# A pick of its own for each of the last two batches, a fourth z buffer and re-ordered engine streams

## What was changed

The batches are put into groups (0, 1), (2, 3), (4, 5), (6), (7) for losses and argmin, so there are five loss products and five argmins in place of four. The split z gets a fourth buffer; the relu outputs keep three. The space comes from laying the last batch's buffers over weights that are no longer used. A new semaphore, `base_ok`, counts the base products, and `z_hi` waits for it before it writes a buffer again. The lists of ScalarE, VectorE, GpSimd and TensorE are re-ordered.

```diff
-    DEEP = 3
+    DEEP = 4
+    groups = [(b, b + 1) for b in range(0, B - 2, 2)] + [(B - 2,), (B - 1,)]
+    group_of = {b: (g, r) for g, members in enumerate(groups) for r, b in enumerate(members)}
+    HD = 3
...
-        v_last = sb("v_last", [P, QT, D])
-        p_last = sb("p_last", [P, SC])
-        z_last = sb("z_last", [P, KD, S])
-        d_last = sb("d_last", [P, KD, 2, R])
+        v_last = wkT_sb
+        z_last = wqT_sb
+        p_last = mc_f[:, :, :].rearrange("p k n -> p (k n)")[:, 0:SC]
+        d_last = wqc[:, 0, :].rearrange("p (k a r) -> p k a r", k=KD, a=2)
...
             def z_hi(b):
                 if b >= DEEP:
                     act.wait_ge(q["h_ready"], b - DEEP + 1)
+                    act.wait_ge(q["base_ok"], b - DEEP + 1)
...
             def losses(g):
-                pe.wait_ge(q["z_sq"], KD * (2 * g + 2))
-                pe.wait_ge(q["z_hi"], KD * (2 * g + 2))
+                b0, b1 = groups[g][0], groups[g][-1]
+                pe.wait_ge(q["z_sq"], KD * (b1 + 1))
+                pe.wait_ge(q["z_hi"], KD * (b1 + 1))
...
-                    last = mm(l_ps[g], pooled[:, 2 * g:2 * g + 2, j], tabs[j // KD][:, j % KD, :], ...)
+                    last = mm(l_ps[g], pooled[:, b0:b1 + 1, j], tabs[j // KD][:, j % KD, :], ...)
```

More of the change, by code:

```diff
@@ L128, in xattn_ffn_program @@
         pooled = sb("pooled", [P, B, 2 * KD])
-        nloss = sb("nloss", [2, B // 2, E])
-        best = sb("best", [2, B // 2, 8])
-        pick = sb("pick", [2, B // 2, 8], u32)
+        nloss = sb("nloss", [2, len(groups), E])
+        best = sb("best", [2, len(groups), 8])
+        pick = sb("pick", [2, len(groups), 8], u32)
         dsel = sb("dsel", [P, 2, 2, KD, 2, R], f32r)
-        h_f = sb("h_f", [P, DEEP, S])
-        ha = sb("ha", [P, DEEP, S], f32r)
-        hb = sb("hb", [P, DEEP, S], f32r)
+        h_f = sb("h_f", [P, HD, S])
+        ha = sb("ha", [P, HD, S], f32r)
+        hb = sb("hb", [P, HD, S], f32r)
         ps_t, ps_v, ps_s, ps_o, ps_z, ps_h = [pb(n) for n in ("ps_t", "ps_v", "ps_s", "ps_o", "ps_z", "ps_h")]
@@ L146, in xattn_ffn_program @@
         h_ps = [ps_h[:, 0:S]] * (B - 1) + [ps_z[:, 0:S]]
-        l_ps = [ps_h[0:2, S:S + E]] * (B // 2 - 1) + [ps_z[0:2, S:S + E]]
+        l_ps = [ps_h[0:len(g), S:S + E] for g in groups[:-1]] + [ps_z[0:1, S:S + E]]
         y_ps = [[ps_y[b % 2][:, t * D:(t + 1) * D] for t in range(QT)] for b in range(B)]
@@ L170, in xattn_ffn_program @@
                  "s_ready max_ok nmax_ok exp_ok pt_ready pt_hi pt_lo o_ready rinv_ok x2_ok st2_ok mom2_ok "
-                 "var2_ok negm_ok rs2_ok z_ok z_ready z_hi z_sq z_lo l_ready nloss_ok best_ok pick_ok dsel_ok "
+                 "var2_ok negm_ok rs2_ok z_ok z_ready z_hi z_sq z_lo l_ready nloss_ok best_ok pick_ok dsel_ok base_ok "
                  "h_ready h_hi relu_ok hb_ok h_lo y_ready fin_ok").split()
@@ L321, in _ @@
             x_lo(2)
+            rstd1(2)
             rstd2(0)
+            x_lo(3)
             normalize(0)
-            rstd1(2)
-            x_lo(3)
             c_lo(3)
+            x_lo(4)
+            x_lo(5)
+            rstd2(1)
             rstd1(3)
-            wb_lo()
-            x_lo(4)
-            rstd2(1)
             normalize(1)
-            rstd2(2)
-            x_lo(5)
-            normalize(2)
             c_lo(4)
             rstd1(4)
+            wb_lo()
+            rstd2(2)
+            c_lo(5)
+            normalize(2)
             rstd1(5)
-            c_lo(5)
-            rstd1(6)
-            c_lo(6)
             x_lo(6)
+            x_lo(7)
             rstd2(3)
             normalize(3)
-            x_lo(7)
+            c_lo(6)
+            rstd1(6)
+            c_lo(7)
             rstd2(4)
@@ L348, in _ @@
             normalize(5)
-            c_lo(7)
             rstd1(7)
@@ L401, in chosen @@
             def chosen(b):
-                act.wait_ge(q["pick_ok"], b // 2 + 1)
-                return act.value_load(pick[b % 2:b % 2 + 1, b // 2, 0:1], min_val=0, max_val=E - 1)
+                act.wait_ge(q["pick_ok"], group_of[b][0] + 1)
+                return act.value_load(pick[group_of[b][1]:group_of[b][1] + 1, group_of[b][0], 0:1], min_val=0, max_val=E - 1)
             def select_down(b, e):
@@ L423, in relu @@
                 act.wait_ge(q["h_ready"], b + 1)
-                if b >= DEEP:
-                    act.wait_ge(q["h_lo"], b - DEEP + 1)
-                    act.wait_ge(q["y_ready"], b - DEEP + 1)
+                if b >= HD:
+                    act.wait_ge(q["h_lo"], b - HD + 1)
+                    act.wait_ge(q["y_ready"], b - HD + 1)
                 bias = bd_sb[:, bass.ds(e, 1)]
-                a.activation(ha[:, b % DEEP, :], h_ps[b], ACT.Relu, bias=bias).then_inc(q["h_hi"], 1)
-                a.activation(h_f[R:2 * R, b % DEEP, :], h_ps[b][R:2 * R, :], ACT.Relu,
+                a.activation(ha[:, b % HD, :], h_ps[b], ACT.Relu, bias=bias).then_inc(q["h_hi"], 1)
+                a.activation(h_f[R:2 * R, b % HD, :], h_ps[b][R:2 * R, :], ACT.Relu,
                              bias=bd_sb[R:2 * R, bass.ds(e, 1)]).then_inc(q["relu_ok"], 1)
-                a.activation(hb[0:R, b % DEEP, :], h_ps[b][0:R, :], ACT.Relu,
+                a.activation(hb[0:R, b % HD, :], h_ps[b][0:R, :], ACT.Relu,
                              bias=bd_sb[0:R, bass.ds(e, 1)]).then_inc(q["hb_ok"], 1)
@@ L486, in _ @@
             c_hi(2)
+            x_hi(2)
             v_hi(1)
-            x_hi(2)
+            split_base_weights()
             exps(1)
@@ L491, in _ @@
             pt_hi(1)
+            x_hi(3)
             t_hi(2)
-            split_base_weights()
-            x_hi(3)
+            split_down_weights()
+            x_hi(4)
             c_hi(3)
-            x_hi(4)
             u_hi(0)
+            t_hi(3)
             exps(2)
+            x_hi(5)
+            pt_hi(2)
+            z_hi(0)
+            z_squares(0)
             c_hi(4)
[L500 to L503, removed]
+            t_hi(4)
@@ L504, in _ @@
             v_hi(3)
-            x_hi(5)
-            z_squares(0)
+            exps(3)
             z_hi(1)
-            exps(3)
+            u_hi(1)
+            pt_hi(3)
+            u_hi(2)
             z_squares(1)
-            t_hi(4)
-            pt_hi(3)
-            z_hi(2)
-            u_hi(1)
-            u_hi(2)
-            x_hi(6)
-            z_squares(2)
[L517 to L534, removed]
+            x_hi(6)
+            v_hi(4)
+            c_hi(5)
+            c_hi(6)
+            x_hi(7)
+            exps(4)
+            e0 = chosen(0)
+            t_hi(5)
+            pt_hi(4)
+            select_down(0, e0)
@@ L535, in _ @@
+            e1 = chosen(1)
+            z_hi(2)
+            u_hi(3)
+            select_down(1, e1)
+            v_hi(5)
+            relu(0, e0)
+            exps(5)
+            z_squares(2)
             pt_hi(5)
             t_hi(6)
+            c_hi(7)
+            z_hi(3)
+            relu(1, e1)
+            z_squares(3)
+            exps(6)
+            pt_hi(6)
+            v_hi(6)
             e2 = chosen(2)
             select_down(2, e2)
-            exps(6)
-            c_hi(7)
+            e3 = chosen(3)
@@ L541, in _ @@
+            t_hi(7)
+            select_down(3, e3)
             z_hi(4)
[L542 to L545, removed]
+            relu(2, e2)
             z_squares(4)
-            t_hi(7)
-            relu(2, e2)
+            exps(7)
+            v_hi(7)
             z_hi(5)
+            pt_hi(7)
             relu(3, e3)
             z_squares(5)
-            exps(7)
-            v_hi(7)
-            pt_hi(7)
+            z_hi(6)
             e4 = chosen(4)
@@ L559, in _ @@
             relu(4, e4)
-            z_hi(6)
-            relu(5, e5)
             z_squares(6)
             z_hi(7)
+            relu(5, e5)
             z_squares(7)
@@ L598, in argmin @@
                     dve.wait_ge(q["lossc_ok"], 1)
-                v.tensor_tensor(nloss[:, g, :], l_ps[g], loss_c[:, :], ALU.add).then_inc(q["nloss_ok"], 1)
+                n = len(groups[g])
+                v.tensor_tensor(nloss[0:n, g, :], l_ps[g], loss_c[0:n, :], ALU.add).then_inc(q["nloss_ok"], 1)
                 dve.wait_ge(q["nloss_ok"], g + 1)
-                v.max(best[:, g, :], nloss[:, g, :]).then_inc(q["best_ok"], 1)
+                v.max(best[0:n, g, :], nloss[0:n, g, :]).then_inc(q["best_ok"], 1)
                 dve.wait_ge(q["best_ok"], g + 1)
-                v.max_index(pick[:, g, :], best[:, g, :], nloss[:, g, :]).then_inc(q["pick_ok"], 1)
+                v.max_index(pick[0:n, g, :], best[0:n, g, :], nloss[0:n, g, :]).then_inc(q["pick_ok"], 1)
             def row_max(b):
@@ L661, in h_lo @@
                 dve.wait_ge(q["h_hi"], b + 1)
-                sub_lo(ha[R:2 * R, b % DEEP, :], h_f[R:2 * R, b % DEEP, :], ha[R:2 * R, b % DEEP, :], q["h_lo"])
+                sub_lo(ha[R:2 * R, b % HD, :], h_f[R:2 * R, b % HD, :], ha[R:2 * R, b % HD, :], q["h_lo"])
             def inverse_sums(b):
```

(181 more changed lines are left out.)

## The program it belongs to

```python
x = x + xattn(layernorm(x), ctx, ctx, w_q, w_k, w_v, causal)
z = layernorm(x)                                  # (8, 256, 256)
base = z @ base_W.T + base_b
m1, m2 = z.mean(axis=1), (z * z).mean(axis=1)     # over the tokens of a batch
losses = (m2 @ inv_var.T - 2 * m1 @ (mu * inv_var).T + sum(mu * mu * inv_var)) / D
idx = argmin(losses over the 8 experts)           # one expert for each batch
h = relu(z @ down_W[idx] + down_b[idx])           # 256 -> 64
y = (h @ up_W[idx] + up_b[idx]) @ conv_W[idx].T + conv_b[idx]
out = x + base + y
```

## Where the time went without the edit

| | before |
|---|---|
| time, median of 3 runs | 96.84 us (96.8 to 97.56) |
| the profiled execution's own time | 96.84 us |
| its span in the trace | 95.1 us |
| PE busy | 86.6 us (91%), 640 matmuls |
| DVE busy | 68.4 us (72%) |
| ACT busy | 63.6 us (67%) |
| POOL busy | 48.4 us (51%) |
| mean granted TensorE clock | 0.99 |

### One profiled run, no edit

One profiled execution on the slowest core, in us unless ns is written; L12 is line 12 of the kernel. 1 busy time (PEld: TensorE's weight loads), 2 busy tenths in 40 slices (PEclk: granted clock), 3 DMA queues, 4 the chain that ended last, 5 costly groups with the idle time before them and its releaser, 6 DMA issues. The chain is left out here.

```text
span 95.1 us, 2171 instructions
## 1 busy us (share of the span) xinstructions
PE 86.6 (91%) x640; PEld 76.0 (80%) x640; DVE 68.4 (72%) x217; ACT 63.6 (67%) x183; POOL 48.4 (51%) x79
## 2 busy tenths in 40 slices
PE   4999899999998999799999988999997999979940
PEld 1378688998868997399999978999996998969720
DVE  4524757797999799989866878669989388713270
ACT  3226466537965776997999498298989737964830
POOL 7506920858869989980589943504933604000000
PEclk9999999999999999999999999999999999999996
DMA  2999999999999600000000270003200110330306
GB/s 38 318 319 368 360 344 354 354 377 355 350 348 350 210 4 0 10 0 0 0 0 10 62 159 0 3 0 110 94 26 0 47 63 0 117 110 0 110 3 218
DMA packets 12858, 13.29 MB, mean 140 GB/s; under 512 B 1096, under 2 KB 12400, under 8 KB 12784
## 3 DMA queue, kind: packets, MB, share of 16 engines
q1 hardware_dynamic: 12560, 12.91, 43.0%
q10 hardware_dynamic: 288, 0.26, 0.8%
HBM read 10.53 MB, written 2.10 MB: 133 GB/s over the span
## 5 line engine op out<-in xcount | busy, mean ns | idle before, releaser
L582 DVE BATCH_NORM_STATS2 stats<-x_sb 128x6 f32<-128x256 f32 x30 | 11.2, 413 | 1.2 <-DMA x_sb<-in_x 1.2
L247 POOL TENSOR_TENSOR cs<-cT_sb,cs 128x512 fp32r<-128x512 f32 x6 | 7.7, 1290 | 7.9 <-ACT cs L360 7.9
L857 PE MATMUL ps_t<-xs,mc 128*128 128x256 f32 x84 | 11.4, 285 | 0.3 <-DVE xs L578 0.3
L857 PEld LDWEIGHTS ps_t<-xs,mc 128*128 128x128 f32 x84 | 10.4, 189 | 0.7 <-DVE xs L578 0.7
L857 PE MATMUL ps_y<-wbs,zs 128*128 128x256 f32 x72 | 9.7, 281 | 0.0
L857 PE MATMUL ps_v<-wvs,cs 128*128 128x256 f32 x72 | 9.7, 283 | 0.0
L673 DVE SCALAR_TENSOR_TENSOR x_sb<-ps_o,rinv,x_sb 128x256 f32<-128x256 f32 x15 | 6.6, 480 | 4.0 <-PE ps_o L857 3.9
L272 POOL TENSOR_SCALAR var<-mom 128x2 f32<-128x2 f32 x8 | 1.8, 220 | 14.7 <-DVE mom L585 11.1
L857 PEld LDWEIGHTS ps_v<-wvs,cs 128*128 128x128 f32 x72 | 9.0, 188 | 0.0
L857 PE MATMUL ps_o<-vs,pts 128*128 128x256 f32 x63 | 8.8, 285 | 0.0
L857 PEld LDWEIGHTS ps_y<-wbs,zs 128*128 128x128 f32 x72 | 8.8, 188 | 0.0
(11 more groups left out here) (155 smaller groups left out, 227.8 us busy)
## 6 DMA issues: line engine op xcount, KB each, us to landing
xT_sb<-in_xT SPq DMA_DIRECT2D x8, 256.0 KB, 6.9
cT_sb<-in_ctxT SPq DMA_DIRECT2D x8, 256.0 KB, 7.1
x_sb<-in_x SPq DMA_DIRECT2D x8, 256.0 KB, 7.1
cw_sb<-in_conv_wT SPq DMA_DIRECT2D x4, 512.0 KB, 6.3
out<-x_sb SPq DMA_DIRECT2D x7, 256.0 KB, 2.1
up_sb<-in_up_aug SPq DMA_DIRECT2D x2, 260.0 KB, 4.7
dw_sb<-in_down_w SPq DMA_DIRECT2D x1, 512.0 KB, 7.2
ua<-ua SPq DMA_DIRECT2D x1, 512.0 KB, 4.2
```

The lines of the kernel that those rows point to most:

```text
L247: g.tensor_tensor(lo, src, raw(hi), ALU.subtract).then_inc(done, 1)
L582: v.bn_stats(stats[:, b % 2, t, :], src[:, b, t, :]).then_inc(st_ok, 1)
L857: return t.matmul(dst, lhsT, rhs, start=start, stop=stop, skip_group_check=True)
```

## On the chip

The edit saved 4.4% of the run time.

| | before | after |
|---|---|---|
| time, median (lowest to highest) | 97.06 us (96.8 to 97.56), 4 runs | 93.12 us (92.33 to 93.66), 4 runs |
| ratio after / before | | 0.9564, interval 0.9504 to 0.9624 |
| the profiled execution's own time | 96.84 us | 92.92 us |
| its span | 95.1 us | 91.1 us |

A forecast was written before the change was run, and what follows sets the result against it. The prediction took TensorE to bound the kernel, with gains only from its idle time or the tail. It counted 0.8 us for the tail and 0.4 for the body: 96.84 - 1.2 = 95.6 us, range 93.8 to 97.3.

The forecast's parts named there:

- That TensorE bounds the kernel: Whole kernel: TensorE is busy 86.56 of 95.10 us, so the change can only fill its idle time or shorten the tail.
- the term for the body: TensorE before the tail: new order and fourth z buffer fill part of some 3.5 us idle, counted as 0.4 us.
- cannot give back more than its idle: TensorE's gain is limited to its idle time: 0.52 + 0.61 = 1.13 us in the tail, some 3.5 us in the body.
- The tail term: Last two batches: batch 6's own pick lets batch 7's selection start about 0.6 to 1.0 us earlier, counted as 0.8 us.
- the 0.61 us of idle before the last expert: TensorE's tail: idle before the last batch's expert, counted with 0.52 us before the loss product as time to win back.
- The strongest way to the other side: Reordered engines meet operands not there yet; each of several chains adds tenths of TensorE idle: about 98 us; slower chance 0.19.

## Afterwards

### Why the prediction failed

**The main cause of the measured 3.9 us is the new order of the lists together with the fourth z buffer; neither gives anything without the other.** Measured: the new lists with three buffers and without the own picks, ratio to the kernel before 1.0045 (1.0 to 1.0089); the fourth buffer on the old lists, 1.003 (0.9978 to 1.0083); both together without the own picks, 0.9498 (0.9418 to 0.9579), the whole gain. The order takes the waits out of TensorE's body, and the buffer lets two base products (those of batches 2 and 3) stand late enough to fill TensorE while ScalarE splits z. With three buffers the same order makes ScalarE wait 2.31 and 3.25 us for these two products, which gives all of it back.

- *That TensorE bounds the kernel, and that the change can gain only where TensorE stands still, was right.* TensorE's stretch from the first projection to the last product's end shrank from 85.46 to 80.91 us at a granted clock of 1.00 in both, with the products of before and four small ones more.
- *The step that failed is the term for the body, 0.4 us out of an estimated 3.5 us of idle.* The prediction took it that the order and the fourth buffer "may fill part of that or open other gaps" and gave them a small share. In fact the waits went: eight of 3.4 us together disappeared from TensorE, two in the tail among them, and two new ones of 0.2 us came. Order and buffer without the own picks brought the kernel from 97.52 to 93.17 us, so this term measures about 4 us and not 0.4.
- *The premise that TensorE "cannot give back more than its idle" was wrong.* The trace before shows 4.03 us of idle in that stretch, 2.90 without the two waits in the tail (the estimate for the body, 3.5, was somewhat high), and TensorE gave back 4.55. Of that, 1.39 us had counted as busy: a record of one product lasts 0.28 us, but the next product of a dense run starts 0.12 us after it, so each gap costs about 0.16 us more than it shows between the records. That this accounts for the 1.39 us is an inference, but the sizes agree: there are eight gaps fewer (5 against 13), and eight times 0.16 us is 1.28.
- *The tail term, 0.8 us for an own pick of batch 6, was too large.* Taking the own picks out of the changed kernel left it at 93.17 us, and putting them alone into the old one left that at 97.65 us (ratio 1.0005). The traces put it at 0.3 us of TensorE's tail, with the old lists and with the new. The selection of batch 7's weights came 0.28 us earlier by it, not 0.6 to 1.0: it no longer stands 0.67 us behind the selection for batch 6, but its own pick ends 0.39 us later (5.29 us after the transposition of z against 4.90), since its loss product now stands behind that of batch 6 and half a base product. And the 0.61 us of idle before the last expert, which the prediction also counted on, is gone with the losses taken in pairs too, where `base(7)`'s second half stands between the last two experts and fills it.
- *The strongest way to the other side, an operand that isn't there yet and new gaps of a few tenths, cost next to nothing where the prediction looked for it.* No wait of TensorE in the changed kernel ends at the base or down weights, which are split at another time than before; the body has one new wait of 0.2 us, for a v split. The danger was real in another place, at the z buffers, and the fourth buffer is what averted it: with three buffers instead, three waits of 1.5, 1.4 and 0.7 us appear.

What is open: how the gain divides among the lists of the four engines. With the two base products moved forward the new lists and the own picks give 1.5% on three buffers (95.6 us, ratio 0.9845, 0.9748 to 0.9941), but no list was exchanged in smaller pieces.

### What to carry to other kernels

When one engine is the limit and is idle for a few tenths in many places, add up all the waits of that engine, and add what its overlapping records hide at each; a new order of the whole may close nearly all of them, so a joint re-ordering is not to be priced as one or two moves. Work that nobody waits for (here the base product) is the filler for such gaps, but holding it back keeps its inputs alive: count the buffers that its late place needs, since one buffer too few turns the filler into a wait for another engine. A buffer or an order that measures as worthless by itself may be half of a pair, so test the two together before dropping either.

### What the runs showed of the hardware

A product's record in the trace is longer than the product's cost in a dense run. TensorE's timeline before, two neighbouring products of an expert:

```profile
63.04 0.28 PE L857 MATMUL ps_y<-ua,ha 128*128 x1
63.16 0.28 PE L857 MATMUL ps_y<-ub,hb 66*128 x1
```

0.28 us each, 0.12 us apart: a stretch may count as busy and still lose time. Seven traces, those that show a granted clock of 1.00 from the first projection to the last product's end, bear the size out. Over that part TensorE's busy time is 80.03 us with 5 gaps between records (the kernel after), 80.56 with 6, 80.49 with 9, 81.17 with 12, 81.43 with 13 (the kernel before), 81.48 and 81.75 with 14. A straight line through these has a slope of 0.16 us for each gap.

The start of the kernel varies between executions. The first projection began at 6.54 us in the kernel before, at 7.13 in the one after, at 7.42 with the own picks on the old lists and at 7.65 with the fourth buffer on the old lists, with the same work ahead of it. In the late ones the first products behind the warm-up took longer, here before and after:

```profile
4.44 0.67 PE L857 MATMUL ps_t<-wkT_sb,wqc 128*128 128x256 f32 x2
4.32 1.19 PE L863 MATMUL ps_t<-wkT_sb,wqc 128*128 128x256 f32 x2
```

The trace's first record of the clock, at 1.00, begins at 4.44 us in the kernel before and at 5.77, 6.25 and 6.78 us in the three late ones; what the clock was ahead of it isn't recorded. So 1.1 us of a profiled span's difference can come from the start, and has to be taken off before two spans are compared.
